# A modulated stage in three fp16 passes instead of one fp32 product, with its output halves interleaved

## The diff under test

E times y is multiplied by a power of two (folded into y) and split into fp16 high and low halves that take the place of E itself: VectorE makes the product into a ring of four buffers, ScalarE rounds it to the high half, GpSimd subtracts to get the low half. VectorE now makes the products of both halves of E, thirteen of them inside the last steps of the recurrence. The weights are split in the same way. Each fp32 product becomes three fp16 passes: high by high, high of E by low of the weights, low of E by high of the weights. The output halves are interleaved (TILES), seven tiles instead of eight have their k = 0 passes ahead, and 17 matmuls of ones stand before the last of these. ScalarE scales X between and behind the high halves. The loads of L1T wait for 23 tiles instead of 16.

```diff
-B_BANKS = (6, 7, 2, 3, 4, 5, 0, 1) * 3 + (7, 0, 1, 2, 6, 5, 3, 4)
+TILES = [(0, 0), (0, 1)]
+for _n in range(2, 9):
+    TILES += [(0, _n), (1, _n - 2)]
+TILES += [(0, _n) for _n in range(9, NG)] + [(1, _n) for _n in range(7, NG)]
+HALF_DONE = TILES.index((0, NG - 1)) + 1
+AHEAD = (0, 2, 8, 10, 6, 1, 4)
+SLOT_BANKS = {0: 3, 2: 5, 8: 6, 10: 4, 6: 2, 1: 1, 4: 0}
+FREED_BY = {p: i for i, p in enumerate(p for p in range(2 * NG) if p not in AHEAD)}
+RINGS = 4
+EY_AT, EY_HI_AT = 49, (50, 51, 52, 53, 54, 55, 56, 57, 59, 60, 62)
+def ey_part(i, part):
+    k, g = i // NG, i % NG
+    return E[:, k, g * 512:(g + 1) * 512].bitcast(F16)[:, part * 512:(part + 1) * 512]
...
 # sync: stores and loads of the modulated rows
-            for n in range(NG):
+            for n in range(HALF_DONE):
                 store_mod(n)
-            for i in range(MODS):
-                sp.wait_ge(mod_stored[i], 16 * (NG // MODS))
+            wait_rows(HALF_DONE)
             for t in range(SLOTS):
                 load_l1(t)
...
 # gpsimd
-            pool.wait_ge(e_first, E_FIRST)
-            for g in range(NG):
-                e = E[:, 0, g * 512:(g + 1) * 512].rearrange("p (l b) -> p l b", b=B)
-                pool.tensor_tensor(e, e, y[:, 0, :].unsqueeze(1).to_broadcast([P, NL, B]), ALU.mult
-                                   ).then_inc(ey_first, 1)
+            for i in range(2 * NG):
+                pool.wait_ge(ey_hi_ready, i + 1)
+                pool.tensor_tensor(ey_part(i, 1), product[:, i % RINGS, :], ey_part(i, 0), ALU.subtract
+                                   ).then_inc(ey_lo_ready, 1)
...
 # scalar
+            def ey_high(i):
+                act.wait_ge(product_ready, i + 1)
+                nc.scalar.activation(ey_part(i, 0), product[:, i % RINGS, :], ACT.Copy).then_inc(ey_hi_ready, 1)
...
+                if t in EY_HI_AT:                 # inside the recurrence
+                    ey_high(EY_HI_AT.index(t))
...
             act.wait_ge(scales_ready, 2)
+            for i in range(len(EY_HI_AT), NG + RINGS):
+                ey_high(i)
+            for i in range(NG + RINGS, 2 * NG):
+                ey_high(i)
+                scale_input(i - NG - RINGS)
+            for g in range(NG - RINGS, T // GROUP):
+                scale_input(g)
...
 # vector
+            def modulate(i):
+                k, g = i // NG, i % NG
+                if i == 0:
+                    dve.wait_ge(ys_ready, 1)
+                    dve.wait_ge(e_first, E_FIRST)
+                if i == NG:
+                    dve.wait_ge(e_second, E_SECOND)
+                if i >= RINGS:
+                    dve.wait_ge(ey_lo_ready, i - RINGS + 1)
+                nc.vector.tensor_tensor(product[:, i % RINGS, :].rearrange("p (l b) -> p l b", b=B),
+                                        E[:, k, g * 512:(g + 1) * 512].rearrange("p (l b) -> p l b", b=B),
+                                        ys[:, k * B:(k + 1) * B].unsqueeze(1).to_broadcast([P, NL, B]), ALU.mult
+                                        ).then_inc(product_ready, 1)
...
+                if EY_AT <= t < EY_AT + 13:       # inside the recurrence
+                    modulate(t - EY_AT)
...
-            dve.wait_ge(e_second, E_SECOND)
-            for n in range(8):
-                modulate(n)
-            for n in range(NG):
+            for i in range(13, NG + RINGS):
+                modulate(i)
+            for n in range(HALF_DONE):
                 evacuate(n)
-                if n + 8 < NG:
-                    modulate(n + 8)
+                m, g = TILES[n]
+                if m == 0 and g + RINGS < NG:
+                    modulate(NG + RINGS + g)
...
 # tensor
             def modulate(n, k):
-                m, g = n // NG, n % NG
-                return mm(banks[B_BANKS[n]][:, :], w1T[:, k, m * P:(m + 1) * P], E[:, k, g * 512:(g + 1) * 512],
-                          k == 0)
+                m, g = TILES[n]
+                i = k * NG + g
+                bank = banks[bank_of(n)][:, :]
+                at = slice(k * D + m * P, k * D + (m + 1) * P)
+                pe.wait_ge(ey_hi_ready, i + 1)
+                mm(bank, w1_hi[:, at], ey_part(i, 0), k == 0)
+                mm(bank, w1_lo[:, at], ey_part(i, 0))
+                pe.wait_ge(ey_lo_ready, i + 1)
+                return mm(bank, w1_hi[:, at], ey_part(i, 1))
+
+            def modulate_tile(n):
+                if n not in AHEAD:
+                    pe.wait_ge(mod_ready, FREED_BY[n] + 1)
+                    modulate(n, 0)
+                modulate(n, 1).then_inc(mod_sum, 1)
 
-            pe.wait_ge(ey_first, NG)
+            pe.wait_ge(w1_lo_ready, 1)
             pe.wait_ge(norm_guess, 1)
-            for n in range(8):
-                if n == 6:
+            for n in AHEAD:
+                if SLOT_BANKS[n] == 1:
                     for f in range(KC):
                         pe.wait_ge(rnn_h[f], T)
+                if n == AHEAD[-1]:
+                    for _ in range(17):
+                        mm(banks[bank_of(n)][:, 0:P], ones[:, :], ones[:, :], True)
                 modulate(n, 0)
...
-            for n in range(8):
-                pe.wait_ge(ey_second, n + 1)
-                modulate(n, 1).then_inc(mod_sum, 1)
-            for n in range(8, LATE):
-                modulate_both(n)
+            for n in range(LATE):
+                modulate_tile(n)
...
             pe.wait_ge(w_lo_ready, CHUNKS)
-            pe.wait_ge(mod_ready, B_BANKS.index(C_AT, 3 * 8) + 1)
+            pe.wait_ge(mod_ready, LATE - 2)
             reset_input(0)
```

More of the change, by code:

```diff
@@ L32, with bank_of @@
 SCALAR_LOADS = {58: 13, 61: 14}
-B_BANKS = (6, 7, 2, 3, 4, 5, 0, 1) * 3 + (7, 0, 1, 2, 6, 5, 3, 4)
+TILES = [(0, 0), (0, 1)]
[8 more added lines that the diff above has]
+EY_AT, EY_HI_AT = 49, (50, 51, 52, 53, 54, 55, 56, 57, 59, 60, 62)
 LATE = 2 * NG - 2
-C_AT = 2
+def bank_of(p):
+    return SLOT_BANKS[p] if p in SLOT_BANKS else bank_of(FREED_BY[p])
 def build_kernel(nc, a, out):
@@ L40, in build_kernel @@
     REFINEMENTS = 3
-    XP, HP, NPEAK = CHUNKS, CHUNKS + 1, CHUNKS + 2
-    SZ, SR, SC, SG, SP, SM, SA, NS = 0, 1, 2, 3, 4, 5, 6, 7
+    W1P, XP, HP, NPEAK = CHUNKS, CHUNKS + 1, CHUNKS + 2, CHUNKS + 3
+    SZ, SR, SC, SG, SP, SM, SW, SA, SE, NS = 0, 1, 2, 3, 4, 5, 6, 7, 8, 9
     ctx = ExitStack()
@@ L78, in build_kernel @@
         scale_m = sb("scale_m", [P, 1])
+        gain_factor = sb("gain_factor", [P, 1])
+        w1_hi = sb("w1_hi", [P, KC * D], F16)
+        w1_lo = sb("w1_lo", [P, KC * D], F16)
+        product = sb("product", [P, RINGS, NL * B])
         scale_neg = sb("scale_neg", [P, 1])
@@ L112, in build_kernel @@
         warm_ps = banks[7]
+        ys = banks[7][:, 0:KC * B]
         rT, zT, mT, pT = (bank[:, 0:KC * B] for bank in (R_ps, Z_ps, M_ps, P_ps))
@@ L154, in build_kernel @@
         w_lo_ready = sem("w_lo_ready")
-        ey_first = sem("ey_first")
-        ey_second = sem("ey_second")
+        ys_ready = sem("ys_ready")
+        product_ready = sem("product_ready")
+        ey_hi_ready = sem("ey_hi_ready")
+        ey_lo_ready = sem("ey_lo_ready")
+        w1_hi_ready = sem("w1_hi_ready")
+        w1_lo_ready = sem("w1_lo_ready")
         mod_sum = sem("mod_sum")
@@ L306, in load_l1, with wait_rows @@
                              ).then_inc(l1_loaded[t % SLOTS], 16)
-            for n in range(NG):
+            def wait_rows(count):
+                for i in range(MODS):
+                    sp.wait_ge(mod_stored[i], 16 * ((count - i + MODS - 1) // MODS))
+            for n in range(HALF_DONE):
                 store_mod(n)
-            for i in range(MODS):
-                sp.wait_ge(mod_stored[i], 16 * (NG // MODS))
+            wait_rows(HALF_DONE)
             for t in range(SLOTS):
                 load_l1(t)
-            for n in range(NG, 2 * NG):
+            for n in range(HALF_DONE, 2 * NG):
                 store_mod(n)
@@ L322, in _ @@
                 if t + SLOTS == T // 2:
-                    for i in range(MODS):
-                        sp.wait_ge(mod_stored[i], 16 * (2 * NG // MODS))
+                    wait_rows(2 * NG)
                 if t + SLOTS < T:
@@ L356, in _ @@
                                ).then_inc(gain_ready, 1)
-            pool.wait_ge(w_peaked, CHUNKS)
-            pool.partition_all_reduce(peak_all[:, 0:CHUNKS], peak[:, 0:CHUNKS], P, bass.bass_isa.ReduceOp.max
+            pool.wait_ge(w_peaked, CHUNKS + 1)
+            pool.partition_all_reduce(peak_all[:, 0:XP], peak[:, 0:XP], P, bass.bass_isa.ReduceOp.max
                                       ).then_inc(w_peaks_shared, 1)
@@ L437, in _ @@
                     weight_high(t - W_HIGH_AT)
+                if t == W_HIGH_AT + CHUNKS:
+                    nc.scalar.activation(w1_hi[:, :], flat(w1T[:, :, :]), ACT.Copy, scale=scale[:, SW:SW + 1]
+                                         ).then_inc(w1_hi_ready, 1)
                 if t in SCALAR_LOADS:
                     load_e(act, SCALAR_LOADS[t])
```

(57 more changed lines are left out.)

## What the kernel has to compute

```python
x = x + rnn(x)         # h = tanh(h @ Wh + x_t @ Wx + b), step after step
x = x + modulated(x)   # the stage that the change touches
x = x + gru(x)         # gates r, z, a candidate, every fourth step a projection
x = x + fused_cell(x)  # fused gates, memory, output

def modulated(Efou, y, weight):          # y is the condition, 128 x 256
    w = weight / sqrt(256) * y[:, None, :]            # (b, o, i)
    w = w * rsqrt(sum(w * w, axis=2, keepdims=True) + 1e-8)
    E = Efou.reshape(b, 256, 64)                      # (b, i, l): the rows read in another order
    return einsum('boi,bil->bol', w, E).reshape(b, 64, 256)
```

## The kernel as it stood

| | us |
|---|---|
| median of three runs (714.21 to 717.15) | 715.57 |
| the profiled execution, its own time | 714.14 |
| its span in the trace | 712.3 |
| TensorE busy | 701.5 (98%) |
| VectorE, ScalarE, GpSimd busy | 503.7, 423.5, 388.5 |

### Profiler output for the unedited kernel

One profiled execution on the slowest core, in us unless ns is written; L12 is line 12 of the kernel. 1 busy time (PEld: TensorE's weight loads), 2 busy tenths in 40 slices (PEclk: granted clock), 3 DMA queues, 4 the chain that ended last, 5 costly groups with the idle time before them and its releaser, 6 DMA issues.

```text
span 712.3 us, 24937 instructions
## 1 busy us (share of the span) xinstructions
PE 701.5 (98%) x10574; PEld 668.8 (94%) x10574; DVE 503.7 (71%) x1188; ACT 423.5 (59%) x1085; POOL 388.5 (55%) x484
## 2 busy tenths in 40 slices
PE   9999999899999999999999999999999999999996
PEld 9999998345899999999999999999999999999995
DVE  3686753663577777777777777777777777777775
ACT  2336433900566676766676666666666666666664
POOL 1400084010367676667677666667666666667664
PEclk9999999999999999999999999999999999999999
DMA  8975456265201010101011010101010110100010
GB/s 349 412 232 175 130 166 175 91 219 206 68 22 46 18 46 17 53 19 47 20 43 47 17 54 17 47 17 47 17 55 17 47 46 18 46 3 32 3 39 24
DMA packets 44303, 56.14 MB, mean 79 GB/s; under 512 B 2728, under 2 KB 36520, under 8 KB 43176
## 3 DMA queue, kind: packets, MB, share of 16 engines
q1 hardware_dynamic: 43376, 52.25, 21.0%
q10 hardware_dynamic: 816, 2.29, 1.0%
HBM read 29.37 MB, written 24.90 MB: 76 GB/s over the span
## 4 chain that ended last, share of the span: by engine, by line
PE 97%; DMA 1%; SPq 1%; DVE 0%; ACT 0%; POOL 0%; issue 0%; ACTq 0%; DVEq 0%; POOLq 0%
PE bank L739 97%; DMA E<-X 1%; SPq L253 1%; DMA x_rows<-X 1%; ACT outT L446 0%; ACT hT L434 0%; DVE X L597 0%; POOL oh L402 0%; DVE E L602 0%; POOL x_lo L405 0%; ACTq L243 0%; DVE h L661 0%; DVE bank L667 0%; DVE X L671 0%; DVE X L664 0%
## 5 line engine op out<-in xcount | busy, mean ns | idle before, releaser
L739 PE MATMUL bank<-x_hi,W_hi 128*128 128x128 f16 x1536 | 219.5, 219 | 2.3 <-POOL x_lo L405 2.3
L739 PE MATMUL bank<-x_hi,W_lo 128*128 128x128 f16 x1536 | 219.5, 219 | 0.0
L739 PE MATMUL bank<-h_hi,W_hi 128*128 128x128 f16 x1340 | 185.6, 219 | 0.0
L739 PE MATMUL bank<-h_hi,W_lo 128*128 128x128 f16 x1340 | 185.6, 219 | 0.0
L739 PEld LDWEIGHTS bank<-x_hi,W_hi 128*128 128x128 f16 x1536 | 150.3, 98 | 3.0 <-POOL x_lo L405 2.5
L739 PEld LDWEIGHTS bank<-x_hi,W_lo 128*128 128x128 f16 x1536 | 150.3, 98 | 0.7 <-issue 0.7
L739 PE MATMUL bank<-x_lo,W_hi 128*128 128x128 f16 x1536 | 148.5, 219 | 0.0
L446 ACT ACTIVATE bank<-bank,small,undo_sum 128x128 f32<-128x128 f32 x286 | 106.2, 429 | 61.1 <-PE bank L739 61.1
L739 PEld LDWEIGHTS bank<-h_hi,W_lo 128*128 128x128 f16 x1340 | 131.1, 98 | 0.0
L739 PEld LDWEIGHTS bank<-h_hi,W_hi 128*128 128x128 f16 x1340 | 131.1, 98 | 0.0
L739 PE MATMUL bank<-h_lo,W_hi 128*128 128x128 f16 x1340 | 129.7, 219 | 0.0
(11 more groups left out here) (95 smaller groups left out, 1293.7 us busy)
## 6 DMA issues: line engine op xcount, KB each, us to landing
l_rows<-mod SPq DMA_DIRECT2D x32, 256.0 KB, 2.0
L1T<-l_rows SPq DMA_DIRECT2D x64, 128.0 KB, 2.1
x_rows<-X SPq DMA_DIRECT2D x15, 512.0 KB, 3.4
out_x<-X SPq DMA_DIRECT2D x15, 512.0 KB, 2.6
X<-in_x SPq DMA_DIRECT2D x3, 2048.0 KB, 25.3
E<-x_rows SPq DMA_DIRECT2D x16, 256.0 KB
E<-x_rows SPq DMA_DIRECT2D x5, 512.0 KB
E<-in_w SPq DMA_DIRECT2D x1, 1792.0 KB, 16.8
```

What stands on the lines that cost most here:

```text
L739: return nc.tensor.matmul(dst, lhsT, rhs, start=start, stop=True, skip_group_check=True)
```

## On the chip

Run time went down by 0.85%.

The changed kernel takes 709.35 us (median of four runs, 707.9 to 710.72), against 715.71 for the kernel before, run beside it (median of four): a ratio of 0.9915, 95% interval 0.9897 to 0.9933. The profiled execution took 707.9 us, its span is 706.0.

The account below looks back on a forecast made before the run. TensorE was taken as the limit between the first stage's recurrence and the next stage's first gate. A gate 4.9 us earlier plus 0.8 us from four last products made 5.7 us: 709.9 us, range 706.0 to 713.0.

Parts of the forecast that it names:

- four late products inside the first step: Last four products, inside the next stage's first step: forecast to save 4 times 0.19, 0.8 us.
- Passes of 0.22 us: TensorE's products between the stages: 0.22 us per 512-column fp16 pass, three taking 0.67 us against 0.86 for one fp32 product.
- The split comes ahead of TensorE and delays its start: Before TensorE's products: GpSimd's low halves at 1.3 us each start TensorE about 5 us late, less three tiles done.
- The queue: L1T loads, 4.4 us of issuing ahead of the stores, delay tile 27's copy; first gate at 170.9, not 175.8 us.
- the sum: Whole kernel: first gate 4.9 us earlier plus 0.8 us from the last four products, together 5.7 us, giving 709.9 us.
- The way to slower: Waits between 130 and 136 us drop the clock to 1.2 GHz all stage: 33 us more, about 743 us; slower 0.08.

## Afterwards

### Why the prediction was right

The forecast was 709.9 us, 706.0 to 713.0; measured were 709.35. The main cause of the 6.3 us is the shorter TensorE time of a product: three fp16 passes take 0.65 us, the fp32 product took 0.86. In the profiled executions the terms, from the end of the wait for E's last rows to the first gate of the next stage, are: a start 1.4 us later (131.04 to 132.44), 8.9 us less for the products up to the last one (44.74 to 35.86 us), and a new wait of 1.94 us ahead of the gate. Together 5.5 us; four late products inside the first step bring 0.8 more, and the loop keeps it all (its last step starts at 703.38 before and 697.05 after). With a fourth pass put in, so that TensorE's time is again that of the fp32 product, the kernel took 718.41 us, slightly above the kernel before beside it (ratio 1.0023): without the shorter passes the rest of the change brings no gain.

**Passes of 0.22 us.** The estimate for a pass of 512 columns was four times the spacing of a 128-column matmul. Measured: 0.216. Small, but over 53 products the 0.02 us of difference in three passes is 1.1 us. The Trainium skill, page "TensorE: Matmul & The Clock Gate", section "Wait — 56ns, not 53.3ns?", gives 215.7 ns for 512 columns at the full clock and 426.7 at the lower one; the trace agrees with both, 0.216 us and, between 134.38 and 134.81 us, 0.43.

**The split comes ahead of TensorE and delays its start.** Right in kind, too large in size: GpSimd's first low half of E's second half was forecast for 133.5 us and came at 132.4, and the last product ended at 168.30, not at 169.8 (136.0 for the third low half and 33.5 for 50 products make 169.5, and the forecast said about 169.8). GpSimd's subtraction takes 1.16 us, not 1.3, and the high half 0.63 us on ScalarE, not 0.72. The row that the 0.72 came from is a copy with a scale read from a tile; the new one has no scale. The Trainium skill, page "ScalarE: Activation LUTs", section "What ACT_TABLE_LOAD costs", says that such an operand adds about 93 ns; the medians of the two copies in the changed kernel, 719 and 627 ns, differ by 92.

**ScalarE and the interleaving.** That the split is on the path into the stage was shown from two sides. With the scaling of X put back ahead of the high halves the last pass of the first product waited until 149.0 us and the kernel took 728.97 us, slower than before. With the tiles in the order by halves ScalarE's 1.56 us for each group paced the first half of the stage and the last product ended 3.3 us later; the time was the same within the intervals (710.83 us), since the wait of 1.94 us ahead of the gate went.

**The queue.** The first gate waits for VectorE's copy of tile 27 out of its bank. The forecast put the gate at 170.9 us, 1.1 behind the last product; measured were 170.24 and 1.94. The cause is the one named: eight loads stand in the queue ahead of the store that frees a buffer. With two loads ahead of it instead, the gate followed the last product at once and the kernel took 707.23 us.

**What the sum left out.** The way to slower was a granted clock that falls in the new waits, for the whole stage. It did fall, but for a few microseconds: 0.69 on the mean of 131 to 136 us. With the clock at 1.00, in the kernel with two loads ahead, the products took 34.83 us instead of 35.86, so 1.0 us is about its price; one execution of each, so an estimate. The errors have opposite signs: shorter passes and an earlier start against the clock, together 1.5 us early for the last product, and then a wait 0.8 us longer than forecast. That the sum came within 0.6 us owes something to luck.

### What to carry to other kernels

Splitting an fp32 product into three fp16 passes pays by the difference of the passes, here a quarter of TensorE's time, only if the split itself is done before TensorE asks for it: price the converting engines per group against the TensorE work that a group releases, and give each new group work for more than one output (here that ended the products 3.3 us earlier, though no gain in time was shown for it). When a stage gets shorter, look at what stood just behind it in the queues; here a third of the gain was held up by loads ahead of a store, and moving six of them got it back. Matmuls that only keep the clock up should be tried without: here the kernel took 707.72 us without them.

### What the runs showed of the hardware

The granted clock fell to the lower level (1.2 GHz) in one execution and not in another over the same stretch, with TensorE given the same work: 0.69 from 131 to 136 us in the changed kernel, 1.00 with two loads ahead of the stores. In the last step of the loop, behind the same wait of 2.33 us, the same 72 matmuls were busy 4.19 us in three of the seven profiled executions (the kernel before, the changed kernel, the one without the ones) and 5.69 to 5.82 in the other four, which makes 1.5 to 1.6 us of the span. So differences of one or two microseconds between single spans can be the clock alone. A mean clock below 1.00 doesn't by itself say that matmuls were slower: over the kernel before's last step it was 0.86, and they were busy 4.19 us as at 1.00. And the ones, 3.96 us of TensorE, did not keep the clock up for certain: it was 1.00 while they ran, fell behind them in the changed kernel, and held behind them with two loads ahead.
